# A fused attention and mixture-of-experts kernel: the first two heads' loads issued by ScalarE, and eight PSUM banks split 4 to 3 instead of 3 to 4 in the heads

## The chip, the cores and the metric

The kernel runs on one core of a Trainium2 chip. A core has a matrix engine (TensorE, PE), a vector engine (VectorE, DVE), an activation engine (ScalarE, ACT), a general engine (GpSimd, POOL), and an engine that mostly issues transfers (SyncE, SP). Each runs its own instruction list in order; they wait for each other with semaphores. SyncE, ScalarE and GpSimd can issue DMA transfers. Matmul results go to PSUM, which has eight banks of 2 KB in each of 128 partitions. The metric is the device time of one execution in microseconds.

## What is computed

One token sequence x of 4096 rows and 256 columns, in float32. Cut to what matters:

```python
xn = layernorm(x)
# attention: 16 heads of width 16, causal
q, k, v = split(xn @ c_attn_w + c_attn_b, 3)
scores = einsum('bhqd,bhkd->bhqk', q, k) / sqrt(16)
scores = where(causal, scores, -max)
attn = softmax(scores)          # heads 0 to 2: rescaled by token region
att = (attn @ v) @ c_proj_w + c_proj_b
# feed-forward: top 2 of 8 experts, at most 1280 slots an expert
h = gelu(expert_in @ w1[e])     # 256 -> 1024
y = h @ w2[e]                   # 1024 -> 256, weighted by the gates, summed
out = x + att + y
```

## The kernel before

There are five stages, one after the other. `stage_tokens` normalises x in eight chunks of 512 tokens, turns each chunk with TensorE, computes the values and router logits, and stores xn. GpSimd keeps a copy of each turned chunk (L337); VectorE and ScalarE may write a turned-chunk buffer again only after that copy (`xT_kept`, two buffers). `stage_queries` computes queries and keys, stores each as a sum of two float16 parts in DRAM (`qk_scratch`), and builds the routing lists.

`stage_experts` runs 71 blocks of 128 routed tokens. For block n GpSimd gathers 128 rows, TensorE turns them (psX, L881), VectorE copies them to `xgT` (L829), TensorE multiplies by w1 (psH, L893), ScalarE applies gelu (L857), TensorE multiplies by w2 (psY, L904), ScalarE copies the result (L863) and SyncE stores it. SyncE loads the 1 MB w1 of block n + 2 (L775) once block n's w1 matmuls are over, and the weights of consecutive blocks alternate between two buffers. SyncE's list has the load for one block and the store of another in turn. From block 4 on TensorE also computes, beside the blocks, the first row maxima of head 0 (psF, L265).

`stage_attend` does the heads. A head's operands are `qa` and `ka`, 128 partitions by 4096 in float16, double buffered by head. Partitions 0 to 49 and 64 to 113 hold the same operands twice, so that two matmuls can run in different row groups of TensorE. `load_head` (L240) fills a head's columns with eight DMAs, four per group. Rows 48 and 49 of `qa` take the negated row maxima, rows 32 to 63 and 96 to 127 of `ka` first get a constant.

A head is 36 quads: for each tile of 512 queries (qt from 7 down to 0) the blocks b of 512 keys, b = 0 to qt. The quad with b = qt is the diagonal one. Per quad TensorE computes four score blocks of 128 keys by 512 queries (psS, L1296; in a diagonal quad three units of less width), ScalarE takes their exp (`probs`, L1246), and TensorE multiplies them by the values (psO, L1318). The products of a quad are issued one quad later: after the third score of the next quad, or in a diagonal quad after all its scores. When a query tile ends, ScalarE copies psO to `oT` (L1253) before its last exp of the following quad, and SyncE stores it (L1065).

The exp needs each row's maximum beforehand. So, mixed with the quads, TensorE computes scores again in the other orientation, in 144 tiles per head of 128 queries by up to 512 keys (psM, L265, with a mask on the diagonal, L255), and VectorE reduces each to a maximum (L1175). A list made by the planner `spread` puts two to six tiles beside each quad, by their widths. Of four tiles the first stands after the first score of the quad, the second and third after the second, none after the third and one after the fourth. Twice per head the maxima are turned by TensorE in a psM bank (`turn_negm`) and copied to `mT` (L1200), and SyncE writes them to `qa` (`negm`, L1055).

`psS` has RING banks and `psM` has MAX_RING banks, used in turn; `psO` has one. A score waits (`exp_done`) for the exp that read its bank RING units before, and a tile waits (`m_done`) for the reduction of the tile MAX_RING units before. TensorE takes scores, tiles and products in one fixed order, so whatever waits holds all behind it. At the end of head h, SyncE's list has the eight loads for a part of head h + 2 ahead of the store of a query tile.

`stage_output` projects the heads' results, adds the experts' and stores.

Of the kernel before, what the change touches and what calls it, by code (L numbers as in the profile page):

```python
# [12 lines left out]
ALU = mybir.AluOpType  # L13
# [39 lines left out]
RING = 3  # L53
MAX_RING = 4
# [103 lines left out]
def build(nc, x, w_attn, b_attn, b_qk, w_proj, b_proj, w_router, w1, w2, consts, masks, out):  # L158
# [3 lines left out]
    with ctx:  # L162
# [124 lines left out]

        def stage_tokens():

            scope = ExitStack()  # L290
            with scope:
# [35 lines left out]
                @block.gpsimd  # L327
                def _(pool):
                    start_counts(pool)
                    pool.memset(ones[:], 1.0).then_inc(s_pool0, 1)  # L330
                    pool.memset(eps[:], EPS).then_inc(s_pool0, 1)
                    pool.memset(v_all[:, :, :, HD:VW], 1.0).then_inc(s_pool0, 1)
                    with pool.Fori(0, NCH // 2) as i:
                        for j in (0, 1):

                            pool.wait_ge(xT_ready[j], START + 2 * i + 2)
                            pool.tensor_copy(xT_all[:, bass.ds(2 * i + j, 1), :].rearrange("p c x -> p (c x)"),  # L337
                                             xT_st[j].rearrange("p k s -> p (k s)")).then_inc(xT_kept[j], 1)
# [405 lines left out]
        def stage_experts(loaded, late_half_loaded, aug_ones):  # L744

            scope = ExitStack()
            with scope:
# [10 lines left out]
                psF = [scope.enter_context(nc.psum_tensor(f"psF{j}", [P, CH], F32)) for j in range(FIRST_RING)]  # L758
                first_ready, first_max, mxp_clear = sem("first_ready"), sem("first_max"), sem("mxp_clear")
# [8 lines left out]
                def _(sp):  # L768
# [15 lines left out]
                    sp.wait_ge(aug_ones, START + 4)  # L784
                    load_head(sp, 0, 0, slice(S // 2, S), late_half_loaded)
                    load_head(sp, 0, 0, slice(0, S // 2), loaded[0])
# [36 lines left out]
                def _(dve):  # L823
# [14 lines left out]
                    for j in (0, 1):  # L838
                        dve.memset(ka[j][32:64, :], SHIFT_UNIT).then_inc(aug_ones, 1)
                        dve.memset(ka[j][96:128, :], SHIFT_UNIT).then_inc(aug_ones, 1)  # L840
# [11 lines left out]
                def _(act):  # L852
# [11 lines left out]

                    gelu(0, 0)
                    with act.Fori(0, NI) as i:
                        for j in (0, 1):
                            gelu(2 * i + j + 1, 1 - j)
                            y_copy(2 * i + j, i, j)
# [69 lines left out]
        def stage_attend(num, rden, den_last, side, o_stored, o_summed, raw_loaded, loaded):  # L939

            scope = ExitStack()
            with scope:  # L942
# [32 lines left out]
                FIRST_UNITS, HEAD_UNITS = 1, NTL + 2  # L975
# [70 lines left out]
                def _(sp):  # L1046
# [11 lines left out]
                    load_head(sp, 1, 1, slice(0, S), loaded[1])  # L1058
# [106 lines left out]
                def _(dve):  # L1165
# [4 lines left out]
                    def tile(n, slot, tile):  # L1170

                        i, c = tile

                        dve.wait_ge(m_ready, START + n + 1)
                        dve.tensor_reduce(mxp[:, i, c:c + 1], psM[:, slot, 0:tile_width(tile)], AX, ALU.max).then_inc(m_done, 1)  # L1175
# [33 lines left out]
                    def step(h, j, g, i):  # L1209
                        before_head = HEAD_UNITS * h + FIRST_UNITS  # L1210
                        for u in range(NQ):
# [6 lines left out]
                            for n in range(max(len(tiles), M_LINKS)):  # L1218
                                if n < len(tiles):
                                    t, _ = tiles[n]  # L1220
                                    unit = t + turns_before(u)
                                    tile(before_head + unit, max_slot(j, unit), STREAM[t])
# [44 lines left out]
                def _(pe):  # L1267
# [9 lines left out]
                    def tile(n, slot, jg, tile):  # L1277

                        pe.wait_ge(m_done, START + n + 1)
                        tile_matmuls(pe, psM[:, slot, :], jg, tile, take_group()).then_inc(m_ready, 1)  # L1280
# [51 lines left out]
                    def step(h, j, g, i):  # L1332
                        before_head = HEAD_UNITS * h + FIRST_UNITS
                        for u in range(NQ):
                            tiles = tiles_of(u, g)
                            last = back(h, j, u, 1)
                            for n in range(4):
# [11 lines left out]
                                for t, of_next in tiles[TILE_SHARE[n] * len(tiles) // 4:TILE_SHARE[n + 1] * len(tiles) // 4]:  # L1349
                                    if t == LATE_AT:  # L1350

                                        pe.wait_ge(loaded[1 - j], START + FIRST_LOAD + LOAD * i)
                                    unit = t + turns_before(u)
                                    tile(before_head + unit, max_slot(j, unit), 1 - j if of_next else j, STREAM[t])
# [133 lines left out]
        loaded, late_half_loaded, aug_ones = sems("loaded"), sem("late_half_loaded"), sem("aug_ones")  # L1488
# [29 lines left out]
```

## Time and profile before

| | |
|---|---|
| median of 3 runs | 2321.35 us (2314.86 to 2332.04) |
| the profiled execution | 2307.28 us |
| its span | 2305.7 us |
| granted TensorE clock, mean | 0.962 |

| engine | busy us | share |
|---|---|---|
| TensorE matmul | 2059.7 | 89% |
| TensorE weight load | 1087.9 | 47% |
| VectorE | 1507.8 | 65% |
| ScalarE | 1324.0 | 57% |
| GpSimd | 475.0 | 21% |

The profile records one execution. A busy share is an average over stages with different limits. In rows of the timeline a number in brackets is the idle time of the engine before the instruction, with what ended it. "psM L265" is a tile or instruction with its line. "PEld" is the load of a matmul's weights, which also shows when TensorE's queue gets to it.

### The profile page before, as it was taken

The page shows a single profiled execution, that of the slowest core. Times are in us where ns is not written, and L with a number is a line of the kernel's source. Part 1 is how long each engine was busy: PE and PEld are TensorE (multiplying, and loading weights), DVE is VectorE, ACT ScalarE, POOL GpSimd, SP SyncE. Part 2 cuts the span into 40 slices and gives each one's busy share as a digit, 9 for nine tenths or more (in the row PEclk, how much of TensorE's full clock was granted, in tenths as well). Part 3 has the DMA queues.
Part 4 walks back from the last instruction along what each step waited for, and adds up shares of the span by engine and source line. Part 5 has one row for each costly group of instructions (what it writes and reads, how often), then busy time and mean ns, then how long its engine had stood idle before and what let it go on. Part 6 is the DMA issues. An engine that isn't in the chain of part 4 may idle for free. (4 is left out here: it accounts for less than half of the span.)

```text
span 2305.7 us, 54024 instructions
## 1 busy us (share of the span) xinstructions
PE 2059.7 (89%) x15890; PEld 1087.9 (47%) x15890; DVE 1507.8 (65%) x2828; ACT 1324.0 (57%) x2547; POOL 475.0 (21%) x693
## 2 busy tenths in 40 slices
PE   6946999999999599898999998999999999999985
PEld 5426888888887133333333333333333333333324
DVE  7760112212112498898898988988989889898703
ACT  1521111111111487787787877877878778778880
POOL 1430111111110103113122130230321312214121
PEclk9968999999999799999999999999999999999998
DMA  5644555454453112212222121221221212212244
GB/s 187 211 134 125 173 165 176 165 177 164 163 178 122 38 38 69 61 51 66 64 50 68 46 73 58 48 73 52 62 62 49 73 58 48 68 55 63 51 165 117
DMA packets 121208, 222.81 MB, mean 97 GB/s; under 512 B 19558, under 2 KB 58902, under 8 KB 120678
## 3 DMA queue, kind: packets, MB, share of 16 engines
q1 hardware_dynamic: 99750, 179.54, 23.5%
q0 software_dynamic: 16608, 35.28, 7.5%
q10 hardware_dynamic: 4576, 4.47, 0.6%
q8 instruction: 156, 2.56, 0.5%
q14 instruction: 118, 0.97, 0.1%
HBM read 158.80 MB, written 73.27 MB: 101 GB/s over the span
## 5 line engine op out<-in xcount | busy, mean ns | idle before, releaser
L1175 DVE TENSOR_REDUCE mxp<-psM 128x1 f32<-128x512 f32 (+2 forms) x2181 | 1241.5, 636 | 174.4 <-PE psM L265 88.6
L1246 ACT ACTIVATE probs<-psS 128x512 f32<-128x512 f32 (+1 forms) x2192 | 1118.1, 598 | 301.8 <-PE psS L1296 277.5
L1296 PE MATMUL psS<-qa,ka 50*128 50x512 f16 (+3 forms) x2304 | 683.4, 372 | 105.3 <-ACT probs L1246 54.9
L265 PE MATMUL psM<-ka,qa 48*128 48x512 f16 (+2 forms) x2181 | 617.4, 369 | 35.2 <-DVE mxp L1175 33.3
L1318 PE MATMUL psO<-probs,vh 128*32 128x512 f32 (+2 forms) x5056 | 592.2, 549 | 0.7 <-ACT probs L1246 0.7
L1296 PEld LDWEIGHTS psS<-qa,ka 50*128 50x128 f16 x2304 | 175.0, 94 | 560.9 <-ACT probs L1246 474.2
L265 PEld LDWEIGHTS psM<-ka,qa 48*128 48x128 f16 x2181 | 177.7, 94 | 245.3 <-DVE mxp L1175 199.8
L893 PE MATMUL psH<-xgT,w_now 128*128 128x128 f32 x2272 | 275.0, 280 | 19.8 <-issue 19.8
L893 PEld LDWEIGHTS psH<-xgT,w_now 128*128 128x128 f32 x2272 | 262.4, 194 | 33.4 <-issue 31.4
L836 DVE TENSOR_REDUCE mxp<-psF 128x1 f32<-128x512 f32 (+2 forms) x123 | 74.1, 641 | 228.0 <-PE psF L265 170.5
L1318 PEld LDWEIGHTS psO<-probs,vh 128*32 128x32 f32 x5056 | 128.2, 109 | 138.5 <-issue 101.8
L829 DVE COPY xgT<-psX 128x256 f32<-128x256 f32 x71 | 30.1, 424 | 243.7 <-PE psX L881 243.7
L1155 POOL COPY vh<-v_all 128x544 f32 x14 | 9.4, 671 | 731.7 <-PE psO L1318 731.7
L863 ACT COPY wv<-psY 128x256 f32<-128x256 f32 x71 | 26.4, 372 | 192.0 <-PE psY L904 192.0
L857 ACT ACTIVATE hT<-psH 128x1024 f32<-128x1024 f32 x36 | 36.8, 1023 | 170.2 <-PE psH L893 170.2
L255 PE MATMUL psS<-maskT,identb 64*128 64x128 bf16 (+3 forms) x1024 | 133.5, 225 | 0.0
L1373 POOL DMA_DIRECT2D o_scratch<-o_scratch x102 | 85.9, 961 | 222.5 <-DMA o_scratch<-o_scratch 120.5
L904 PE MATMUL psY<-w_sb,hT 128*128 x576 | 130.4, 379 | 0.2 <-ACT wv L863 0.2
L255 PE MATMUL psM<-maskS,identb 64*128 64x128 bf16 x968 | 127.9, 219 | 0.0
L904 PE MATMUL psY<-w_sb,wqk 128*128 x560 | 126.7, 379 | 0.0
L904 PEld LDWEIGHTS psY<-w_sb,hT 128*128 128x128 f32 x576 | 106.6, 190 | 13.4 <-issue 0.4
L857 ACT ACTIVATE wqk<-psH 128x1024 f32<-128x1024 f32 x35 | 35.8, 1024 | 129.9 <-PE psH L893 129.9
(150 smaller groups left out, 1322.5 us busy)
## 6 DMA issues: line engine op xcount, KB each, us to landing
w_now<-w SPq DMA_DIRECT2D x71, 1024.0 KB, 4.9
o_scratch<-oT SPq DMA_DIRECT2D x128, 256.0 KB, 3.9
o_scratch<-o_scratch POOLq DMA_DIRECT2D x45, 256.0 KB, 4.0
y_scratch<-wv SPq DMA_DIRECT2D x71, 128.0 KB, 1.7
w_sb<-w SPq DMA_DIRECT2D x8, 1024.0 KB, 6.1
qa<-qk_scratch SPq DMA_DIRECT2D x116, 64.0 KB
ka<-qk_scratch SPq DMA_DIRECT2D x116, 64.0 KB
w_sb<-x SPq DMA_DIRECT2D x8, 512.0 KB, 5.2
```

The lines of the kernel that those rows point to most:

```text
L255: ins = pe.matmul(out_at, identb[a][half, :], mask[a][half, cols], start=False, stop=(a == 1), tile_position=(r, 0))
L265: ins = pe.matmul(out_at[:, 0:w], qa[j][rows, i * P:(i + 1) * P], ka[j][rows, c * CH:c * CH + w], start=True, stop=not diagonal, tile_posi ...
L829: dve.tensor_copy(xgT[j][:], psX[:, 0:D].rearrange("p (k t) -> p k t", k=KD)).then_inc(xgT_ready, 1)
L836: dve.tensor_reduce(mxp[:, i, c:c + 1], psF[t % FIRST_RING][:, 0:tile_width(FIRST_TILES[t])], AX, ALU.max).then_inc(first_max, 1)
L857: act.activation(hT[j], psH[j][:], ACT.Gelu).then_inc(hT_ready, 1)
L893: ins = pe.matmul(psH[j][:, c, :], w1_now[j][:, k, c * P:(c + 1) * P], xgT[j][:, k, :], start=(k == 0), stop=(k == KD - 1))
L904: ins = pe.matmul(psY[:, 0:D], hT[j][:, k, :], w2_sb[:, bass.ds(expert, 1), k, :].rearrange("p e d -> p (e d)"), start=(k == 0), stop=(k = ...
L1175: dve.tensor_reduce(mxp[:, i, c:c + 1], psM[:, slot, 0:tile_width(tile)], AX, ALU.max).then_inc(m_done, 1)
L1246: act.activation(probs[u % 2][:, m, 0:w], psS[:, n % RING, 0:w], ACT.Exp).then_inc(exp_done, 1)
L1296: ins = pe.matmul(out_at[:, col:col + w], ka[j][rows, kb * P:(kb + 1) * P], qa[j][rows, (qt + 1) * CH - w:(qt + 1) * CH], start=True, stop ...
L1318: ins = pe.matmul(psO[32 * group:32 * group + 32, lo:hi], vh[j][:, 4 * b + kb, :], probs[u % 2][:, m, at:at + hi - lo], start=(b == 0), st ...
L1373: pool.dma_start(o_dram[bass.ds(h, 1), first:end, cols].rearrange("h r s -> (h r) s"), o_dram[bass.ds(h, 1), 32 * g + first:32 * g + end, ...
```

## The change

It has three parts.

1. The constants in `ka` are written by GpSimd in `stage_tokens`, behind its three first memsets and ahead of the copies of turned chunks, and no longer by VectorE at the start of the experts.
2. The loads of heads 0 and 1 leave SyncE. ScalarE issues them: the late half of head 0 ahead of its first gelu, the early half of head 0 after the copy of block 1, and the two halves of head 1 after those of blocks 2 and 3. ScalarE's loop over blocks starts at block 4.
3. In the heads psS has four banks and psM three (before: three and four). A head's 146 tile units don't divide by three, so one unit per head is skipped: the last tile counts for two on both semaphores.

```diff
-RING = 3
-MAX_RING = 4
+RING = 4
+MAX_RING = 3
...
                     pool.memset(v_all[:, :, :, HD:VW], 1.0).then_inc(s_pool0, 1)
+                    pool.wait_ge(s_pool0, START + 3)
+                    for n, (j, r) in enumerate(((0, 32), (0, 96), (1, 32), (1, 96))):
+                        pool.memset(ka[j][r:r + 32, :], SHIFT_UNIT).then_inc(aug_ones, 1)
+                        pool.wait_ge(aug_ones, START + n + 1)
                     with pool.Fori(0, NCH // 2) as i:
...
                     load_w1(0, 0)
                     load_w1(1, 1)
-                    sp.wait_ge(aug_ones, START + 4)
-                    load_head(sp, 0, 0, slice(S // 2, S), late_half_loaded)
-                    load_head(sp, 0, 0, slice(0, S // 2), loaded[0])
                     with sp.Fori(0, NI - 1) as i:
...
-                    for j in (0, 1):
-                        dve.memset(ka[j][32:64, :], SHIFT_UNIT).then_inc(aug_ones, 1)
-                        dve.memset(ka[j][96:128, :], SHIFT_UNIT).then_inc(aug_ones, 1)
                     dve.memset(mxp[:], -3.0e38).then_inc(mxp_clear, 1)
...
+                    act.wait_ge(aug_ones, START + 4)
+                    load_head(act, 0, 0, slice(S // 2, S), late_half_loaded)
                     gelu(0, 0)
-                    with act.Fori(0, NI) as i:
+                    for n in range(HEADS_LOADED):
+                        gelu(n + 1, (n + 1) % 2)
+                        y_copy(n, n // 2, n % 2)
+                        if n == 1:
+                            load_head(act, 0, 0, slice(0, S // 2), loaded[0])
+                        if n > 1:
+                            load_head(act, 1, 1, slice((n - 2) * S // 2, (n - 1) * S // 2), loaded[1])
+                    with act.Fori(HEADS_LOADED // 2, NI) as i:
...
-                FIRST_UNITS, HEAD_UNITS = 1, NTL + 2
+                PAD = -(NTL + 2) % MAX_RING
+                FIRST_UNITS, HEAD_UNITS = 1, NTL + 2 + PAD
...
-                    load_head(sp, 1, 1, slice(0, S), loaded[1])
                     negm(0, 0, late=True)
...
-                        dve.tensor_reduce(mxp[:, i, c:c + 1], psM[:, slot, 0:tile_width(tile)], AX, ALU.max).then_inc(m_done, 1)
+                        dve.tensor_reduce(mxp[:, i, c:c + 1], psM[:, slot, 0:tile_width(tile)], AX, ALU.max).then_inc(m_done, 1 + skipped)
...
-                        tile_matmuls(pe, psM[:, slot, :], jg, tile, take_group()).then_inc(m_ready, 1)
+                        tile_matmuls(pe, psM[:, slot, :], jg, tile, take_group()).then_inc(m_ready, 1 + skipped)
```

The order on two engines shows parts 1 and 2. SyncE at the start of the experts: w_now is a w1 buffer, y_scratch the experts' result. Before, from the second w1 load on (the second group of eight loads of the sixteen is left out):

```order
L775 DMA w_now<-w 128x2x1024
L244 DMA qa<-qk_scratch 32x1x2048
L245 DMA qa<-qk_scratch 16x2048
L246 DMA ka<-qk_scratch 32x1x2048
L248 DMA ka<-qk_scratch 16x2048
L787 UNCONDITIONAL_BRANCH
L787 ISA
L771 TENSOR_LOAD expert_of
L771 ISA x2
L775 ISA
L775 DMA w_now<-w 128x2x1024
```

and of the change, from the second w1 load on:

```order
L782 DMA w_now<-w 128x2x1024
L791 UNCONDITIONAL_BRANCH
L791 ISA
L778 TENSOR_LOAD expert_of
L778 ISA x2
L782 ISA
L782 DMA w_now<-w 128x2x1024
L787 ISA
L787 DMA y_scratch<-wv 128x256
```

The four rows of head loads, which occur four times before, are gone between the w1 loads of blocks 1 and 2. ScalarE in the same stage, where hT and wqk are the two buffers of gelu results; of the change, from the gelu of block 2:

```order
L858 ACTIVATE hT<-psH 128x1024
L864 COPY wv<-psY 128x256
L244 DMA qa<-qk_scratch 32x1x2048
L245 DMA qa<-qk_scratch 16x2048
L246 DMA ka<-qk_scratch 32x1x2048
L248 DMA ka<-qk_scratch 16x2048
L244 DMA qa<-qk_scratch 32x1x2048
L245 DMA qa<-qk_scratch 16x2048
L246 DMA ka<-qk_scratch 32x1x2048
L248 DMA ka<-qk_scratch 16x2048
L858 ACTIVATE wqk<-psH 128x1024
L864 COPY wv<-psY 128x256
```

Eight loads now stand between the copy of a block and the next gelu, after blocks 1, 2 and 3; eight more stand ahead of the first gelu. In the heads TensorE's order is the same in both kernels. It is shown for two quads, with the semaphores that are waited for, as it is before:

```order
L1296 MATMUL psS<-qa,ka 128x512 [waits exp_done]
L265 MATMUL psM<-ka,qa 128x512 [waits m_done]
L1296 MATMUL psS<-qa,ka 128x512 [waits exp_done]
L265 MATMUL psM<-ka,qa 128x512 [waits m_done] x2
L1296 MATMUL psS<-qa,ka 128x512 [waits exp_done]
L1318 MATMUL psO<-probs,vh 32x512 [waits o_copied,exp_done]
L1318 MATMUL psO<-probs,vh 32x512 x3
L1296 MATMUL psS<-qa,ka 128x512 [waits exp_done]
```

Nothing moves there; what changes is how far back the awaited exp and reduction lie.

## Rows read from the trace of the kernel before

**Rows 1.** Stretches: busy us by engine (PE, PEld, DVE, ACT, POOL), clock, DMA share, GB/s.

```profile
751.00:774.00 23.00, 0.00 (x0) 0.00 (x0) 0.00 (x0) 0.00 (x0) 6.66 (x10) 0.50 0.19 68
775.00:2240.00 1465.00, 1350.27 (x11488) 497.20 (x11484) 1258.17 (x2337) 1160.52 (x2305) 321.03 (x478) 0.98 0.23 61
```

**Rows 2.** Timeline, start of the experts: start, us, engine, line, operation.

```profile
152.64 3.47 DVE L839 MEMSET ka<- 32x4096 f16 x1 [1.18 <-PEq L472]
...
160.52 0.69 PE L881 MATMUL psX<-cst,xg 128*128 128x128 f32 x2 [9.90 <-DMA xg<-xn_scratch,gidx]
...
170.70 8.86 PE L893 MATMUL psH<-xgT,w_now 128*128 128x128 f32 x64
...
180.22 3.28 SPq L248 DMA_DIRECT2D ka<-qk_scratch  x1
...
184.74 0.42 SPq L775 DMA_DIRECT2D w_now<-w  x1
...
201.20 5.46 PE L893 MATMUL psH<-xgT,w_now 128*128 128x128 f32 x32 [17.97 <-issue]
```

**Rows 3.** Timeline, start of the heads.

```profile
746.51 0.73 SPq L244 DMA_DIRECT2D qa<-qk_scratch  x1
...
751.23 2.51 SPq L1055 DMA_DIRECT2D qa<-mT  x4
...
774.77 0.60 PE L1296 MATMUL psS<-qa,ka 50*128 50x512 f16 x1 [25.22 <-DMA qa<-mT]
```

**Rows 4.** Timeline in the heads, a window of four tiles.

```profile
1205.30 1.06 PE L1318 MATMUL psO<-probs,vh 128*32 128x512 f32 x8
...
1206.72 2.07 ACT L1246 ACTIVATE probs<-psS 128x512 f32<-128x512 f32 x4 [0.32 <-PE psS L1296]
...
1207.37 0.09 PEld L1296 LDWEIGHTS psS<-qa,ka 50*128 50x128 f16 x1 [0.53 <-ACT probs L1246]
```

**Rows 5.** Timeline in the heads, weight loads and VectorE, a window of five tiles.

```profile
1176.55 0.16 PEld L1318 LDWEIGHTS psO<-probs,vh 128*32 128x32 f32 x8
1177.54 0.09 PEld L1296 LDWEIGHTS psS<-qa,ka 50*128 50x128 f16 x1 [0.84 <-ACT probs L1246]
...
1178.75 0.09 PEld L265 LDWEIGHTS psM<-ka,qa 48*128 48x128 f16 x1 [0.66 <-DVE mxp L1175]
...
1179.15 0.16 PEld L1318 LDWEIGHTS psO<-probs,vh 128*32 128x32 f32 x8 [0.23 <-ACT probs L1246]
...
1178.00 1.89 DVE L1175 TENSOR_REDUCE mxp<-psM 128x1 f32<-128x512 f32 x3 [0.35 <-PE psM L265]
```

**Rows 6.** Timeline, product groups of one head: first and last of 32, and two.

```profile
1154.08 0.16 PEld L1318 LDWEIGHTS psO<-probs,vh 128*32 128x32 f32 x8 [0.23 <-issue]
...
1195.88 0.16 PEld L1318 LDWEIGHTS psO<-probs,vh 128*32 128x32 f32 x8 [0.23 <-issue]
1198.45 0.16 PEld L1318 LDWEIGHTS psO<-probs,vh 128*32 128x32 f32 x8
...
1229.20 0.58 PEld L1318 LDWEIGHTS psO<-probs,vh 128*32 128x32 f32 x12 [0.23 <-issue]
```

**Rows 7.** Timeline, GpSimd and VectorE in the token stage.

```profile
3.32 1.00 POOL L332 MEMSET v_all<- 128x512 f32 x1
...
26.66 0.68 DVE L377 COPY w_sb<-psT 128x512 f32<-128x512 f32 x1
```

**Rows 8.** Groups of the whole span; waits of 867 to 2148; DMA issues.

```profile
L1175 DVE TENSOR_REDUCE mxp<-psM 128x1 f32<-128x512 f32 (+2 forms) x2181 | 1241.5, 636 | 174.4 <-PE psM L265 88.6 <-PE psM L255 74.8 <-DVE mT L1200 3.2
...
PEld psS L1296 <- ACT probs L1246: 399.6, 565, 3.6
...
PEld psM L265 <- DVE mxp L1175: 181.8, 341, 0.8
...
w_now<-w SPq DMA_DIRECT2D x71, 1024.0 KB, 4.9
```

**Rows 9.** Timeline at a boundary between heads.

```profile
1148.95 0.58 ACT L1253 COPY oT<-psO 128x512 f32<-128x512 f32 x1 [3.28 <-DMA o_scratch<-oT]
...
1150.09 0.59 PE L1296 MATMUL psS<-qa,ka 50*128 50x512 f16 x1 [2.66 <-ACT probs L1246]
```

More of the change, by code:

```diff
@@ L286, in build @@
         w2_loaded = sem("w2_loaded")
+        aug_ones = sem("aug_ones")
         def stage_tokens():
@@ L758, in stage_experts @@
                 psF = [scope.enter_context(nc.psum_tensor(f"psF{j}", [P, CH], F32)) for j in range(FIRST_RING)]
+                HEADS_LOADED = 4
                 first_ready, first_max, mxp_clear = sem("first_ready"), sem("first_max"), sem("mxp_clear")
@@ L1168, in _, with tile @@
                     dve.sem_inc(m_done, MAX_RING)
-                    def tile(n, slot, tile):
+                    def tile(n, slot, tile, skipped=0):
                         i, c = tile
                         dve.wait_ge(m_ready, START + n + 1)
-                        dve.tensor_reduce(mxp[:, i, c:c + 1], psM[:, slot, 0:tile_width(tile)], AX, ALU.max).then_inc(m_done, 1)
+                        dve.tensor_reduce(mxp[:, i, c:c + 1], psM[:, slot, 0:tile_width(tile)], AX, ALU.max).then_inc(m_done, 1 + skipped)
                     def finish(n, late, tiles, part):
@@ L1221, in step @@
                                     unit = t + turns_before(u)
-                                    tile(before_head + unit, max_slot(j, unit), STREAM[t])
+                                    tile(before_head + unit, max_slot(j, unit), STREAM[t], PAD if t == NTL - 1 else 0)
                                 if n < M_LINKS and u == EARLY_OVER + 1:
@@ L1275, in take_group, with tile @@
                         return GROUPS[taken[0] % 2]
-                    def tile(n, slot, jg, tile):
+                    def tile(n, slot, jg, tile, skipped=0):
                         pe.wait_ge(m_done, START + n + 1)
-                        tile_matmuls(pe, psM[:, slot, :], jg, tile, take_group()).then_inc(m_ready, 1)
+                        tile_matmuls(pe, psM[:, slot, :], jg, tile, take_group()).then_inc(m_ready, 1 + skipped)
                     def scores(h, j, u, g):
@@ L1350, in step @@
                                     if t == LATE_AT:
-                                        pe.wait_ge(loaded[1 - j], START + FIRST_LOAD + LOAD * i)
+                                        pe.wait_ge(loaded[1 - j], START + FIRST_LOAD + LOAD * i + (0 if j else FIRST_LOAD))
                                     unit = t + turns_before(u)
-                                    tile(before_head + unit, max_slot(j, unit), 1 - j if of_next else j, STREAM[t])
+                                    tile(before_head + unit, max_slot(j, unit), 1 - j if of_next else j, STREAM[t],
+                                         PAD if t == NTL - 1 else 0)
                             unit = done_in(u + 1, g) - 1 if u + 1 < NQ else None
@@ L1487, in build @@
         stage_queries()
-        loaded, late_half_loaded, aug_ones = sems("loaded"), sem("late_half_loaded"), sem("aug_ones")
+        loaded, late_half_loaded = sems("loaded"), sem("late_half_loaded")
         stage_experts(loaded, late_half_loaded, aug_ones)
```

## The prediction

> **What bounds the kernel now.** The busy shares of the page only say that TensorE is the fullest engine, so I went on to the table by stretches [rows 1]. It shows a hole, 751 to 774, without any TensorE work, and one long stretch, the heads, 775 to 2240, where TensorE, VectorE and ScalarE are each over 79% busy. The timeline at the start of the experts [rows 2] and of the heads [rows 3] shows two more holes and what fills none of them. The heads' own timeline came last, since an average over three nearly full engines hides which one is waited for.
>
> First hole [rows 2]: four VectorE memsets run back to back from 152.64, 3.47 each, and the xgT copy that the first expert matmuls need stands behind them. The first turned tile is in PSUM at 161.2, the matmuls start at 170.70. Second hole: SyncE issues sixteen head loads (one of the last, at 180.22, is held 3.28) and only then, at 184.74, the w1 load of block 2, whose matmuls start at 201.20 after 17.97 idle. Third hole [rows 3]: SyncE issues head 1's eight loads from 746.51 and behind them the negated maxima (qa<-mT) at 751.23. The first scores wait for these until 774.77. In that time the DMA moves 68 GB/s with its engines 0.19 busy [rows 1].
>
> The heads. I call the time from the start of one product group (psO) to that of the next a window. There are 36 per head, each with four scores and B row-maximum tiles. [Rows 4] show a plain one with B = 4: products at 1205.30, 1.00 later the fourth score, its exp from 1206.72, and the third score of the next quad waits for that exp until 1207.37. The loop is products 1.00, score to exp 0.42, exp 0.52 (2.07 for four), to the waiting score 0.13, from there to the products 0.32: 2.39. Three score banks decide it. [Rows 5] show a window with B = 5: products 1176.55, first tile beside the score at 1177.54, VectorE starts on it at 1178.00 and takes 0.63, the fifth tile goes out at 1178.75 after a wait for VectorE, products at 1179.15: 2.60. The fifth tile waits for the first: four tile banks decide it. The windows from 1154.08 to 1229.20 are 31 and take 75.12, 2.42 each [rows 6].
>
> **The change, part by part.** *Memsets to GpSimd.* The first expert matmuls can start some 9.4 earlier. I take 8, for ScalarE's eight loads now run beside the first two w1 loads. On GpSimd the memsets stand ahead of the xT copies. Their price isn't in the trace: VectorE needs 3.47 for one [rows 2], GpSimd 1.00 for an eighth of the elements per partition [rows 7], so one lies between 3.47 and 8.0 and the four end between 18 and 36. The first xT copy must be done at 26.66, when VectorE turns the third chunk [rows 7]. Ended at 18 they cost nothing, at 36 some 10. I take 2, nearer the lower end, as half of that GpSimd row may be its short scattered runs.
>
> *Loads on ScalarE.* The hole of 17.97 goes, since w1 of block 2 no longer stands behind sixteen loads. The bytes remain. One whole head took from 746.51 until nearly 774.77 at 68 GB/s [rows 1, 3], so a half takes some 13, and three halves now drain beside blocks 1 to 6. A w1 load goes out some 6 ahead of its matmuls and lands in a median of 4.9 [rows 8], so about 1 is spare. Were each of five loads 2.6 late, 1.6 of it would show: 8. Bounds: 0 if they don't disturb each other, 35 if w1 waits out three halves. ScalarE issues eight loads in about 5 (746.51 to 751.23 on SyncE [rows 3]) between y_copy and the next gelu. TensorE needs that gelu only after the following block's w1 matmuls, so I take nothing for it, unless the queue fills as in the 3.28 of [rows 2]. Experts together: -8 -18 +8 = -18, between -26 and +9.
>
> In [rows 1] the DMA engines are 0.19 busy while head 1 is loaded. The Trainium skill, "DMA: Bandwidth & Descriptors", section "Why a DMA increments its semaphore by 16 and not by 1", says that a transfer whose slowest dimension is 2 runs on two of the sixteen engines; by that rule, the trace agrees. Its section "Issuing engines are not separate DMA queues" speaks against this part: to issue from another engine saves issue time only. By it the sum would be at the upper bound, some 27 worse.
>
> *Start of the heads.* The maxima stand behind nothing, go out at 749.9 (where SyncE's last head load now stands), take 2.51 to issue and about 2 to land: 754.5 instead of 774.77, -20. Head 1's loads must be long done, and are, over 500 earlier. Bounds -16 and -22.
>
> *Score banks 3 to 4.* The third score no longer waits for the exp of the score before it in the ring; the products still do. Loop: 1.00 + 0.42 + 0.52 + 0.13 = 2.07 where nothing else decides. Between heads the 137 units leave the last unit and the next head's first in one bank. That wait lies in front of a longer one, which both kernels have: the copy of psO waits 3.28 for a store that SyncE issues behind eight loads [rows 9].
>
> *Tile banks 4 to 3.* Now the fourth tile waits for the first, as the fifth does in [rows 5]: 1.00 + 0.46 + 0.63 + 0.12 + 0.40 = 2.60 for B = 4. Each further tile adds one reduction, about 0.61 (between the 0.57 of 1241.5 over 2181 [rows 8] and the 0.63 of [rows 5]). Before a diagonal quad its masked last scores lie between tile and products: about +0.19 (2.57 against 2.39, 1195.88 to 1198.45 [rows 6]). Behind a diagonal quad the products are 0.3 shorter, so VectorE's own work decides, 4 x 0.61 = 2.44, about as before.
>
> B follows from the planner's list: the tiles after the fourth score, and those of the next quad before its third. Of the 31 windows 17 have B = 4 and are not behind a diagonal: 12 at 2.60 and 5 at 2.79, 45.2. Five have B = 5, some with narrow tiles: 15.1. Five have B = 3: 2.10 each, 10.5. Four have B = 4 behind a diagonal: 9.8. In two the transpose of the maxima takes a bank too: +0.6 together. Sum 81.2 against 75.12: +6.1 per head. At the boundary the third score (1150.09 [rows 9]) drops out ahead of the products, -0.5. I take +5.5 per head. Fifteen heads have all their tiles: +82. In the last head tiles end after six windows, and 0.2 less in some 25 is -5. Bounds per head: +2.5 (only the 12 plain windows pay, 0.21 each) and +7.
>
> VectorE is busy 1241.5 on tiles [rows 8], some 82 per head, and a head takes 91.5 (1465 [rows 1] over 16). It could not have followed windows of 2.07 anyway: four reductions are 2.44. Faster scores buy little where VectorE is full, and a bank less costs there at once.
>
> **Sum.** +2 -18 -20 +82 -5 = +41 on the profiled execution's own 2307.3: 2348. The median of the runs shown is 2321.35, 14 above, so I predict 2362.
>
> **Rivals.**
> *A: faster, the score banks decide everywhere.* If VectorE's backlog at a product group were long enough that the fourth tile's bank came free in time, windows would fall to VectorE's own work: about -5 per head, -75 -36 -5: 2205. For it: the score loads wait 399.6 for exp, the tile loads 181.8 for VectorE [rows 8]. Against it: when the last tile goes out the backlog is three reductions less 0.12, 1.71, and to the next tile's reduction are 0.40 + 1.00 + 0.46 = 1.86. It decides once that is below 1.71. 8%.
> *B: no change.* Only the plain windows pay: +38 -36 -5: 2318. For it: a window takes 2.42 in the mean now, more than the loop of 2.39, so VectorE's backlog already carries over from one to the next. Against it: [rows 5]. 23%.
> *C: loads collide.* ScalarE is held by its full queue and w1 comes late for six blocks by 5 each: +22: 2384. 11%.
> *D: GpSimd's memsets hold VectorE.* Its casts and tensor_scalars of the first chunk wait for three memsets of 4: +12: 2374. Nothing in the profile speaks for it. 5%.
> The Trainium skill, "SBUF — State Buffer", section "Who interferes with whom", has this lock for VectorE's two-port casts; no run here shows it yet.
> *Forecast*, the tile bank costs more than all else gives: 53%.
>
> **Chances.** A measurement of this kernel tells about 1% from no change, 23: 2298 to 2345. The forecast's own range is 2340 to 2395 (7 x 15 with -31 at the top, 4 x 15 with -41 at the bottom); C and D lie inside it. B adds 2305 to 2340. The range 2308 to 2395 leaves out A and the ends of the others, some 0.15. Slower by over 1%: C, D and nearly all of the forecast, 0.66; within 1%: B and the rest, 0.26; faster: A, 0.08.
>
> **What will show it.** Right: plain windows with B = 4 at 2.60 and with B = 3 at about 2.1; waits of psM loads for VectorE far over 181.8, of psS loads for exp far under 399.6; first expert matmul near 162, block 2 near 175, first score near 755. Wrong: windows with B = 4 still at 2.4 (A, B), gaps before the w1 matmuls of blocks 3 to 7 (C), longer xT chunks (D). The size hangs on the 0.40 from last tile to products: at 0.20 the heads cost 2.5 less each.

## The result, and the profile after

| | before | changed |
|---|---|---|
| median (range) | 2321.35 (2314.86 to 2332.04) | 2356.52 (2355.60 to 2364.37) |
| profiled execution's own time | 2307.3 | 2364.37 |
| its span | 2305.7 | 2362.2 |

The ratio is 1.016, 95% interval 1.012 to 1.020: slower by over 1%. Measured once more, the changed kernel took 2365.73 (1.0205, interval 1.0187 to 1.0224). The predicted 2362 lies between the two. The profiled execution of before was a short one of its kernel and that of after the longest of three, so the spans stand 56.5 apart where the medians stand 35 apart. What follows explains the 56.5; the sum of the prediction was +41.

| stretch | before | after | measured | predicted |
|---|---|---|---|---|
| until the first expert matmuls | 170.70 | 172.30 | +1.6 | -6 |
| from there to the first score | 604.1 | 583.3 | -20.8 | -30 |
| first score to first products | 3.9 | 4.5 | +0.6 | 0 |
| heads 0 to 14 | 1388.2 | 1464.5 | +76.3 | +82 |
| head 15, first to last products | 81.9 | 78.3 | -3.6 | -5 |
| behind them | 57.0 | 59.3 | +2.3 | 0 |

**Token stage and first expert blocks.** The timeline of after, GpSimd and VectorE near 4 and TensorE from 170 on:

```profile
4.46 14.27 POOL L337 MEMSET ka<- 32x4096 f16 x4
8.76 10.43 DVE L374 TENSOR_SCALAR w_sb<-w_sb,mv,rstd 128x256 f32<-128x256 f32 x4
24.67 1.38 DVE L374 TENSOR_SCALAR w_sb<-w_sb,mv,rstd 128x256 f32<-128x256 f32 x4
...
170.47 0.69 PE L891 MATMUL psX<-cst,xg 128*128 128x128 f32 x2 [12.94 <-DMA xg<-xn_scratch,gidx]
172.30 9.34 PE L903 MATMUL psH<-xgT,w_now 128*128 128x128 f32 x64
...
185.15 3.73 PE L903 MATMUL psH<-xgT,w_now 128*128 128x128 f32 x32
...
206.40 5.84 PE L903 MATMUL psH<-xgT,w_now 128*128 128x128 f32 x32 [6.60 <-issue]
...
230.13 5.93 PE L903 MATMUL psH<-xgT,w_now 128*128 128x128 f32 x32 [6.70 <-issue]
...
242.15 3.81 PE L903 MATMUL psH<-xgT,w_now 128*128 128x128 f32 x32 [2.03 <-issue]
```

The four GpSimd memsets take 3.57 each, nearly what VectorE's did [rows 2]. But four tensor_scalar of VectorE that run meanwhile take 10.43, against 1.38 for the same four sixteen microseconds later. One by one, the first three take 2.92, 3.67 and 3.68, and each ends 0.15 behind the end of a memset; the fourth starts when the memsets are over and takes 0.40. The token stage is late by about 9 from there, and the last of it reaches the experts as 6.9 (VectorE's last operation on the routing lists, tokens<-psB, starts at 158.15 instead of 151.24). The 9.4 of VectorE's memsets [rows 2] are gone: between the first turned tile and the matmuls there are 1.8, where there were 10.2. All of that gain went into the late token stage and a gather some 3 longer. ScalarE's loads run beside the first weights too: block 0's w1 takes 12.0 from issue to landing, 5.1 before, and lands at 171.66, just ahead of the matmuls at 172.30.

Block 2 starts at 185.15 instead of 201.20: the hole of 17.97 is gone. Then blocks 4, 6 and 7 wait for their w1, and behind the two longer waits 32 matmuls take 5.8 to 5.9 instead of 3.73. The table by stretches has the granted clock there, first behind the idle time, then a block later:

```profile
206.00:210.00 4.00, 3.60 (x17) 3.63 (x18) 0.00 (x0) 0.00 (x0) 0.00 (x0) 0.50 0.26 77
...
216.00:219.00 3.00, 3.00 (x30) 3.00 (x29) 0.00 (x0) 0.33 (x1) 0.00 (x0) 1.00 0.38 126
```

That is 1.2 GHz after 6.60 idle, and 2.4 GHz again a block later. By block 8 the timeline stands at 250.01, against 248.49 before: nothing is left of the 16. The issuing rows of the same stretch:

```profile
194.93 0.38 SPq L782 DMA_DIRECT2D w_now<-w  x1
...
201.65 2.00 ACTq L248 DMA_DIRECT2D ka<-qk_scratch  x1
201.72 0.38 SPq L782 DMA_DIRECT2D w_now<-w  x1
...
204.46 3.79 ACTq L245 DMA_DIRECT2D qa<-qk_scratch  x1
...
218.13 0.38 SPq L782 DMA_DIRECT2D w_now<-w  x1
...
220.60 5.72 ACTq L245 DMA_DIRECT2D qa<-qk_scratch  x1
...
228.90 1.02 ACT L858 ACTIVATE wqk<-psH 128x1024 f32<-128x1024 f32 x1 [12.57 <-issue]
...
231.70 0.38 SPq L782 DMA_DIRECT2D w_now<-w  x1
```

The weights of one block and the loads of a half head go out together, and ScalarE itself is held in the issue of a load for up to 5.72, with the gelu behind it. The weights end the waits. The w1 loads of blocks 4, 6 and 7 go out at 194.93, 218.13 and 231.70 and land after 11.4, 11.9 and 10.4, each within 0.1 of the start of its matmuls; the median before was 4.9 [rows 8]. ScalarE's hold comes in at block 7. SyncE's list has the store of block 4 ahead of that w1 load, and the copy for this store stands behind the held gelu and runs only at 229.82.

**Start of the heads.** SyncE issues the negated maxima with nothing ahead of them; [rows 3] had 25.22 here:

```profile
751.93 2.52 SPq L1066 DMA_DIRECT2D qa<-mT  x4
755.64 0.61 PE L1306 MATMUL psS<-qa,ka 50*128 50x512 f16 x1 [3.99 <-DMA qa<-mT]
```

**The heads.** Table by stretches (the columns of [rows 1]) of 1465 us among them, VectorE's group and the waits of the whole span, then the timeline of two windows, of four tiles and of three:

```profile
760.00:2225.00 1465.00, 1301.70 (x11017) 478.50 (x11018) 1265.05 (x2311) 1120.60 (x2176) 301.74 (x450) 0.98 0.21 54
```
```profile
L1185 DVE TENSOR_REDUCE mxp<-psM 128x1 f32<-128x512 f32 (+2 forms) x2181 | 1264.2, 638 | 205.8 <-PE psM L255 95.4 <-PE psM L265 85.1 <-DVE mT L1210 4.7
```
```profile
PEld psM L265 <- DVE mxp L1185: 358.9, 619, 0.9
PEld psS L1306 <- ACT probs L1256: 271.7, 313, 1.8
```
```profile
766.25 0.16 PEld L1328 LDWEIGHTS psO<-probs,vh 128*32 128x32 f32 x8 [0.23 <-ACT probs L1256]
...
768.45 0.09 PEld L265 LDWEIGHTS psM<-ka,qa 48*128 48x128 f16 x1 [0.64 <-DVE mxp L1185]
...
768.78 0.16 PEld L1328 LDWEIGHTS psO<-probs,vh 128*32 128x32 f32 x8 [0.23 <-ACT probs L1256]
...
770.85 0.16 PEld L1328 LDWEIGHTS psO<-probs,vh 128*32 128x32 f32 x8 [0.36 <-ACT probs L1256]
```

The waits here are those of heads 1 to 14 (856 to 2225). The weight loads of the tiles now wait 358.9 for VectorE (181.8 in [rows 8]) and those of the scores 271.7 for exp (399.6). VectorE's own work per tile is unchanged, 638 against 636 ns [rows 8]: it does no more, it is waited for more. The fourth tile's weights are held until 768.45 and the products follow 0.33 later; that window is 2.52 long, and the next one, of three tiles, 2.07.

Means over heads 1 to 14 of the times between product groups (each mean over 56 to 168 windows):

| windows of a head | before | after | forecast |
|---|---|---|---|
| B = 4, plain (12) | 2.33 | 2.63 | 2.60 |
| B = 4 before a diagonal (5) | 2.57 | 2.76 | 2.79 |
| B = 4 behind a diagonal (4) | 2.47 | 2.39 | 2.45 |
| B = 5 (5), sum | 12.74 | 15.09 | 15.1 |
| B = 3 (5) | 2.39 | 2.07 | 2.10 |
| 31 windows | 75.3 | 80.4 | 81.2 |
| all 36 | 92.6 | 97.8 | |

The plain windows of before are not one kind. Five of the twelve take 2.39 and then 2.60, a loss of 0.21. Three, which end at a group of twelve products, take 1.96 and then 2.57, a loss of 0.61.

**Last head.** Its windows are shorter, 2.07 for 2.39, and 8.9 are gained by its last product group but one. The last group then comes after a gap of 7.53:

```profile
2290.18 2.01 SPq L1075 DMA_DIRECT2D o_scratch<-oT  x1
...
2294.80 2.44 SPq L1404 DMA_DIRECT2D rden<-rden_scratch  x2
...
2301.80 0.59 ACT L1263 COPY oT<-psO 128x512 f32<-128x512 f32 x1 [5.25 <-DMA o_scratch<-oT]
...
2302.94 1.94 PE L1328 MATMUL psO<-probs,vh 128*32 128x512 f32 x8 [6.02 <-ACT probs L1256]
```

ScalarE's copy of the outputs waits for an earlier store of oT, which SyncE issues among the loads of v_all and rden for the end. Faster windows reach this store before it is done.

### The profile page after: what moved, and what is told of

Read it like the earlier page. It is cut to its first block and busy times, and to the rows that moved or that the text cites. A ratio compares the mean times of both kernels' runs of the same rounds, so it can differ in the third digit from the quotient of the medians.

```text
span 2362.2 us, 54073 instructions
## 1 busy us (share of the span) xinstructions
PE 2075.7 (88%) x15890; PEld 1090.3 (46%) x15890; DVE 1528.2 (65%) x2824; ACT 1349.3 (57%) x2547; POOL 489.5 (21%) x697
## 5 line engine op out<-in xcount | busy, mean ns | idle before, releaser
L1185 DVE TENSOR_REDUCE mxp<-psM 128x1 f32<-128x512 f32 (+2 forms) x2181 | 1264.2, 638 | 205.8 <-PE psM L255 95.4
L1256 ACT ACTIVATE probs<-psS 128x512 f32<-128x512 f32 (+1 forms) x2192 | 1135.2, 591 | 323.8 <-PE psS L1306 269.3
L265 PE MATMUL psM<-ka,qa 48*128 48x512 f16 (+2 forms) x2181 | 667.1, 371 | 124.0 <-DVE mxp L1185 117.7
L1306 PE MATMUL psS<-qa,ka 50*128 50x512 f16 (+3 forms) x2304 | 673.8, 373 | 29.8 <-issue 18.1
L265 PEld LDWEIGHTS psM<-ka,qa 48*128 48x128 f16 x2181 | 179.7, 94 | 430.3 <-DVE mxp L1185 389.1
L1306 PEld LDWEIGHTS psS<-qa,ka 50*128 50x128 f16 x2304 | 169.3, 94 | 389.0 <-ACT probs L1256 319.7
L255 PE MATMUL psM<-maskS,identb 64*128 64x128 bf16 x968 | 133.5, 222 | 0.0
```

What stands on the lines that cost most here:

```text
L255: ins = pe.matmul(out_at, identb[a][half, :], mask[a][half, cols], start=False, stop=(a == 1), tile_position=(r, 0))
L265: ins = pe.matmul(out_at[:, 0:w], qa[j][rows, i * P:(i + 1) * P], ka[j][rows, c * CH:c * CH + w], start=True, stop=not diagonal, tile_posi ...
L1256: act.activation(probs[u % 2][:, m, 0:w], psS[:, n % RING, 0:w], ACT.Exp).then_inc(exp_done, 1)
L1306: ins = pe.matmul(out_at[:, col:col + w], ka[j][rows, kb * P:(kb + 1) * P], qa[j][rows, (qt + 1) * CH - w:(qt + 1) * CH], start=True, stop ...
```

## The experiments

**The two halves of the change apart.** e1 keeps the banks of before (RING 3, MAX_RING 4, no PAD) and takes the rest of the change; e2 is before with only the banks changed.

```diff
 e1, against the changed kernel:
-RING = 4
-MAX_RING = 3
+RING = 3
+MAX_RING = 4
-                PAD = -(NTL + 2) % MAX_RING
+                PAD = 0
 e2, against before:
-RING = 3
-MAX_RING = 4
+RING = 4
+MAX_RING = 3
 and PAD and skipped, as in the change
```

> The changed kernel with three score banks and four tile banks as before (and no skipped unit): only the loads by ScalarE and the memsets on GpSimd are left of the change. If the parts add up, the first scores of the heads start near 755 instead of 774.8, the heads' windows are those of before (31 windows 75.3), and the whole is about 19 faster than before: 2302, ratio 0.992. If the collision of loads in blocks 3 to 7 came from something in the banks, the gaps of some 6.6 before two blocks' w1 matmuls would be gone and it would be some 35 faster.

> The kernel before with four score banks and three tile banks, loads and memsets as before. If the banks alone cost what the heads show, head period goes from 92.5 to 97.6 (15 times 5.1), the last head gives back about 4: 2321 + 73 = 2394, ratio 1.031. If part of the heads' extra time came from the loads, it is less, and the windows of four tiles are nearer 2.4.

e1: 2300.33, ratio 0.992 (0.989 to 0.994). e2: 2385.7, ratio 1.029 (1.026 to 1.032). Both as expected, and the product, 1.021, is near the higher of the two measurements of the changed kernel, 1.016 and 1.0205. In e1 the 31 windows of a head take 75.4, as before; in e2 80.4, as after. So the banks cost about 67. The loads, together with the memsets on GpSimd, gain about 19, and all of it at the start of the heads: the gaps of blocks 4, 6 and 7 stand in e1 too (7.03, 6.13 and 1.76 idle).

**Which bank does it.** e3 is e2 with three banks for scores; one bank stands unused.

```diff
-RING = 4
+RING = 3
```

> As the run with the banks alone, but with three score banks too, so one PSUM bank stays unused: the tile bank is taken away and nothing given. Theory (the fourth tile waits for the first): plain windows with four tiles stay at 2.60, windows with five at 3.0, and only those with three go back from 2.07 to 2.39; about 2 more per head, last head 9 more: near 2430, ratio 1.047. Rival (the fourth score bank itself disturbs the heads, for instance through the order in which banks are freed): windows with four tiles return to 2.4 and the time to 2321.

2418.62, ratio 1.044 (1.041 to 1.047). The waits behind the weight loads of e3, whole span:

```profile
L265 PEld LDWEIGHTS psM<-ka,qa 48*128 48x128 f16 x2181 | 180.0, 94 | 431.5 <-DVE mxp L1176 393.9 <-issue 3.5
L1297 PEld LDWEIGHTS psS<-qa,ka 50*128 50x128 f16 x2304 | 172.4, 94 | 492.1 <-ACT probs L1247 405.6 <-issue 30.3 <-DMA qa<-mT 25.7
```

The same rows of after have 389.1 and 319.7. The plain window is 2.63 and the five B = 5 windows take 15.1 with three tile banks, whether the scores have three or four. The fourth score bank moves only the windows that tiles don't bind: B = 3 from 2.39 to 2.07. It is worth 33 (2418.6 - 2385.7), the fourth tile bank, beside three for scores, 100 (2418.6 - 2319.0).

**What in the tile bank is waited for.** e7 is the changed kernel with shorter reductions.

```diff
-dve.tensor_reduce(mxp[:, i, c:c + 1], psM[:, slot, 0:tile_width(tile)], AX, ALU.max)
+dve.tensor_reduce(mxp[:, i, c:c + 1], psM[:, slot, 0:tile_width(tile) // 2], AX, ALU.max)
```

> The changed kernel, but VectorE's row-maximum reads only the first half of the columns of each tile of scores; this leaves out the maximum over half of the keys, and nothing else. Each reduction then takes some 0.33 us instead of 0.64. Theory (with three banks for row maxima a window waits for the chain of one bank: matmuls, reduction, and the wakes between): the plain window of four tiles falls from 2.63 by the reduction's share in one chain, to about 2.25, and the 31 windows of a head from 80.4 to about 71. Rival (the window is VectorE's work in sum, four reductions, and not the chain of a bank): it falls to TensorE's own 2.07 and the 31 windows to 65. Time by the theory some 2355 - 15.5 x 9.5 = 2208, by the rival 2355 - 15.5 x 15 = 2120.

2241.24, ratio 0.965 (0.959 to 0.971). VectorE's group of the full-width tiles between 775 and 2240, first in after, then in e7:

```profile
L1185 DVE TENSOR_REDUCE mxp<-psM 128x1 f32<-128x512 f32 x1799 | 1119.8, 682 | 159.1 <-PE psM L265 80.3 <-PE psM L255 57.5 <-DVE mT L1210 1.6
```
```profile
L1185 DVE TENSOR_REDUCE mxp<-psM 128x1 f32<-128x256 f32 x1796 | 653.9, 418 | 510.9 <-PE psM L265 426.8 <-PE psM L255 81.8 <-DVE mT L1210 1.6
```

One reduction is shorter by 0.26, four by 1.06. The common plain window went from 2.60 to 2.33, so by 0.27: one reduction of the four is in the loop. VectorE is idle three times as long and the window still isn't at 2.07. That is the chain of one bank, not VectorE's work in sum. The size was off (2208 expected): a reduction of half the columns isn't half as long, and the 31 windows fell to 73.1 instead of 71.

**GpSimd's memsets.** e4 is the changed kernel with the constants written by VectorE inside a wait of the query stage.

```diff
-pool.wait_ge(s_pool0, START + 3)
-for n, (j, r) in enumerate(((0, 32), (0, 96), (1, 32), (1, 96))):
-    pool.memset(ka[j][r:r + 32, :], SHIFT_UNIT).then_inc(aug_ones, 1)
-    pool.wait_ge(aug_ones, START + n + 1)
+if m == 6:
+    for j in (0, 1):
+        dve.memset(ka[j][:, :], SHIFT_UNIT).then_inc(aug_ones, 1)
-act.wait_ge(aug_ones, START + 4)
+act.wait_ge(aug_ones, START + 2)
```

> The changed kernel, but the constants in ka are written by VectorE in the query stage, where it waits 11.5 for a TensorE result, with one memset over all 128 partitions per buffer instead of four on GpSimd in the token stage. Theory (GpSimd's memsets hold VectorE's tensor_scalars: four took 10.43 instead of 1.38): these take 1.4 again, the token stage is 9 shorter, the two memsets of 3.5 hide in the wait: 8 faster than the changed kernel, 2348. Rival (the delay of the token stage has another source, or the query stage absorbs it anyway): within 2 of 2356.

2355.33, ratio 1.016 (1.014 to 1.018): not apart from the changed kernel's 1.016, though its trace has the first products at 753.31 instead of 760.09. So both were measured again, side by side.

> The changed kernel itself, once more, as the standard for the run below that moves only the constants of ka: 2356 us, ratio 1.0165.

> The changed kernel with the constants of ka written by VectorE in the query stage, once more, beside the changed kernel. Theory (the four tensor_scalar of VectorE held during GpSimd's memsets push the whole program by 6 to 9 us): 7 us under the changed kernel of the same call, ratio 1.0135. Rival (some later wait gives the gain back, the experts' weights above all): within 2 us of the changed kernel, ratio 1.016.

2365.73, ratio 1.0205 (1.0187 to 1.0224), against 2351.53, ratio 1.0147 (1.0129 to 1.0166). In e4 the four operations are short again, though they are the same instructions at the same place:

```profile
8.90 1.38 DVE L370 TENSOR_SCALAR w_sb<-w_sb,mv,rstd 128x256 f32<-128x256 f32 x4
...
136.32 3.47 DVE L682 MEMSET ka<- 128x4096 f16 x1 [0.80 <-issue]
```

The memsets on GpSimd cost something. The lengthening is plain in every trace; how much of it reaches the end isn't settled. The first pair of medians, not measured side by side, differs by 1 and the second pair by 14, and the first products of the profiled executions by 6.8 and 12.4. In e4 the first expert matmuls, at 165.77, again follow the landing of block 0's w1, at 165.06, which took 11.9: ScalarE's loads cost something there also without the memsets.

**Why the loads are slow.** [Rows 1] had the DMA engines 0.19 busy in a stretch in which the whole kernel waited for them. e5 is the kernel before, e6 the changed one, with each load cut into pieces of one part of 16 partitions, so that none has an outer dimension of 2.

```diff
-eng.dma_start(qa[j][r:r + 2 * HD, cols], qk_dram[0, 0:2, f, cols])
-eng.dma_start(qa[j][r + 2 * HD:r + 3 * HD, cols], qk_dram[0, 0, f, cols])
-eng.dma_start(ka[j][r:r + 2 * HD, cols],
-              qk_dram[1, 0:1, f, cols].to_broadcast([2, HD, cols.stop - cols.start]))
-eng.dma_start(ka[j][r + 2 * HD:r + 3 * HD, cols], qk_dram[1, 1, f, cols])
+for p, part in ((0, 0), (1, 1), (2, 0)):
+    eng.dma_start(qa[j][r + p * HD:r + (p + 1) * HD, cols], qk_dram[0, part, f, cols])
+for p, part in ((0, 0), (1, 0), (2, 1)):
+    eng.dma_start(ka[j][r + p * HD:r + (p + 1) * HD, cols], qk_dram[1, part, f, cols])
```

> The kernel before with one edit: each load of load_head is cut into pieces of 16 partitions (the same bytes, issued by the same engine at the same places), instead of pieces whose outermost dimension is 2. Theory (the loads of heads are slow because a DMA with an outermost dimension of 2 is spread over two of the 16 DMA engines): the 17.97 us of idle TensorE ahead of the second expert block shrinks to under 4, the wait of the first score for qa (25.2 us) to under 5, the DMA share of the stretch ahead of the heads rises from 0.1 for a much shorter time. Sum about -14 to -18 and -18 to -22: 2282 us, ratio 0.984. Rival (the time of a load hangs on its bytes or on the queue's order, not on its shape): both holes stay within 2 us, ratio 1.00. Second rival (more DMAs to issue hold SP's queue): the holes grow, ratio 1.01.

> The changed kernel with the same edit in load_head (pieces of 16 partitions, twice the number of DMAs). Theory (the 16 us that the experts had won by block 2 are given back in blocks 4, 6 and 7 because weights queue behind slow loads on two DMA engines): the idle times of 5.8 to 6.7 us ahead of blocks 4, 6 and 7 fall under 2, the experts end some 12 to 15 us earlier, and with the last products' gap smaller the sum is 2355 - 16 = 2339, ratio 1.008. Rival (ACT is held at the issue of its loads, whatever their shape, and the gelu behind it comes late): the gaps stay or grow with twice the issues, ratio 1.016 to 1.02.

e5: 2281.65, ratio 0.983 (0.976 to 0.989). e6: 2338.16, ratio 1.008 (1.005 to 1.010). Block 2 and the first score of e5, and the stretch ahead of that score:

```profile
187.03 6.72 PE L892 MATMUL psH<-xgT,w_now 128*128 128x128 f32 x32 [4.78 <-issue]
...
750.82 0.61 PE L1295 MATMUL psS<-qa,ka 50*128 50x512 f16 x1 [13.07 <-DMA qa<-mT]
```
```profile
731.00:754.00 23.00, 5.00 (x26) 2.17 (x24) 5.56 (x13) 4.19 (x8) 8.43 (x15) 0.61 0.65 92
```

And blocks 4, 5 and 6 of e6:

```profile
203.21 3.81 PE L902 MATMUL psH<-xgT,w_now 128*128 128x128 f32 x32 [1.28 <-issue]
213.09 5.25 PE L902 MATMUL psH<-xgT,w_now 128*128 128x128 f32 x32 [2.39 <-issue]
224.41 3.81 PE L902 MATMUL psH<-xgT,w_now 128*128 128x128 f32 x32 [2.12 <-issue]
```

The 2282 expected of e5 was met, but its two parts weren't, so the sum is right by luck. 17.97 idle became 4.78, where under 4 was expected, and 25.22 became 13.07, where under 5 was. In the profiled executions e5 is 25.7 shorter than before, 24 of it ahead of the first products; the rest of the 35 between the medians is that the profiled execution of before was a short one.

The main point stands: the waits shrank, and the DMA engines are 0.65 busy instead of 0.19 with more DMAs to issue, not fewer. With bytes, issuing engine and place the same, the shape of a load set its time. In the changed kernel the waits ahead of blocks 4 to 7 fell from 15.3 in sum to 5.8, and block 7 starts at 232.22 instead of 242.15. The rival, that ScalarE is held whatever the shape, falls: its longest row of issues there is 2.57, of three DMAs. The waits did not all fall under 2, as expected: block 5 waits 2.39 and block 6 2.12. Over half of the wait at the heads remained in e5, since the maxima still stand behind head 1's loads. The Trainium skill, "DMA: Bandwidth & Descriptors", section "Why a DMA increments its semaphore by 16 and not by 1", has a copy spread over as many engines, up to 16, as divide its slowest dimension; by that rule the loads of 32 partitions, whose slowest dimension is 2, go from 2 engines to 16, and the trace agrees in direction.

**A better version.** e8 has the loads on ScalarE in pieces, e4's memsets, and the banks of before. e9 is e5 with e4's memsets: the loads stay on SyncE. e12 is e8 once more, measured side by side with e9.

> The changed kernel's loads of heads 0 and 1 on ACT, but in pieces of 16 partitions, the constants of ka written by VectorE in the query stage, and the banks of the kernel before (three for scores, four for row maxima). Theory: the time of loads alone (ratio 0.992), less 8 us for the token stage and 12 to 15 us for the expert blocks 4 to 7: 2300 - 22 = 2278, ratio 0.982. Rival (the expert blocks are bound by the weights' own transfers, and what the first blocks win is given back whatever the loads do): 2292, ratio 0.988.

> The kernel before (loads of heads on SP at their old places, banks three and four) with the loads in pieces of 16 partitions and the constants of ka written by VectorE in the query stage. Theory (once the loads are fast, the engine that issues them matters little): the 2282 of the split alone less the 9.4 us of memsets ahead of the experts: 2273 us, ratio 0.980, within 4 us of the version that issues them on ACT. Rival (SP's loads still stand ahead of the weights, and the gain ahead of the experts is lost at the second block): 2281, ratio 0.984.

> The version with split loads on ACT, constants of ka in the query stage and the banks of the kernel before, once more: 2270 us, ratio 0.980. If the engine that issues the loads matters once they are split, this stands 5 us or more below the version with the loads on SP; if not, within 4 us.

e8: 2269.68, ratio 0.980 (0.972 to 0.988). Side by side, e9: 2270.77, 0.981 (0.977 to 0.985), and e12: 2257.49, 0.974 (0.972 to 0.976). So the loads on ScalarE, at their earlier time, are still worth some 13, where under 4 was expected. The size is not firm: e8 is the same kernel as e12 and took 12 more. First score of e9, then of e12:

```profile
741.00 0.60 PE L1297 MATMUL psS<-qa,ka 50*128 50x512 f16 x1 [12.77 <-DMA qa<-mT]
```
```profile
735.11 0.61 PE L1304 MATMUL psS<-qa,ka 50*128 50x512 f16 x1 [4.00 <-DMA qa<-mT]
```

5.9 of the difference stand there. The Trainium skill, "DMA: Bandwidth & Descriptors", section "Issuing engines are not separate DMA queues", would have moving an issue save issue time only. In the experts the trace agrees: e12 reaches the experts' last matmuls 2.9 later than e9. At the heads I read the gain as that of the earlier time, not of the other engine, though no run parts the two: head 1's loads are done long before, so the small transfer of maxima has no others ahead of it. Another 8 lie in heads 0 to 14, most of it in three windows at each change of heads, which take 0.66 less in sum in e12; the cause is open.

## Why the prediction was right or wrong

- *Tile banks 4 to 3, score banks 3 to 4.* Right, in mechanism and size: +5.1 per head for the +5.5, each kind of window of after within 0.06 of its forecast. The working did not know that some plain windows took 1.96 before; its sum holds since it took all of before as one number, 75.12. e2 and e3 show that the tile bank takes and the score bank gives, e7 that one reduction of the bank's chain is in the loop. Rival A, that VectorE's backlog would hide the lost bank, fell with the plain windows at 2.63. Rival B fell too: it needed only the plain windows to pay, and B = 5 pays 2.35 per head in sum, the three plain windows of 1.96 another 1.8. The planner's list gave each window's B, and with it the sign.
- *Start of the heads, -20.* Right: from the issue of the maxima to the first score there are 3.7 instead of 23.5, a gain of 19.8. That the first score is at 755.64 for "near 755" is luck. The number leaves out what the prediction itself gives the stages before, +2 and -18; with them it would be 739. It fits because those stages gained nothing: the maxima go out at 751.93, before at 751.23.
- *Memsets to GpSimd, +2.* Wrong. The step counted only when GpSimd would be free for its copies, and there it was too careful: 3.57 each, the low end. What it gave 5% as rival D is what happened: three operations of VectorE stood for about one memset each, +9 in the token stage, +6.9 at the experts. They were tensor_scalars; the casts came after the last memset. The Trainium skill, "SBUF — State Buffer", section "Who interferes with whom", has this lock between GpSimd and VectorE, held for a whole instruction; the trace agrees, and the rule had deserved more than 5%. "Nothing in the profile speaks for it" was no evidence against it: in the kernel before, GpSimd's copies of turned chunks, 1.04 each, all fall beside VectorE's batch_norm_stats or beside nothing, never beside a tensor_scalar.
- *Experts, -8 -18 +8.* The -18 came: block 2 starts 16 earlier, and 17.7 earlier counted from the first matmuls. The -8 did not arrive, though the 9.4 of memsets are gone: the token stage is 6.9 late, the gather 3 longer, and block 0's w1 lands 7 slower. So the first matmul, "near 162", and block 2, "near 175", missed by 10. The +8 was mis-sized: the collision took all 16 back. The step spread the lateness over five loads at 2.6 each, while in the trace two loads are some 7 late, those of blocks 4 and 6, each with a half head's loads going out beside it. Each of the two gaps also leaves TensorE's clock low for the next matmuls, another 2 per block. And nothing was taken for a held ScalarE, since TensorE doesn't need the gelu so soon. TensorE doesn't, but SyncE's list needs the copy behind it, and so block 7's w1 went out late. Rival C, given 11%, has this mechanism. It had six blocks late by 5, 30 in all, where the trace has three, 15.3 idle in sum and 4 of slow matmuls: the cost lies between the forecast's 8 and C's 30.
- *Last head, -5.* Measured -3.6 and +2.3 behind it. The windows gained 8.9; the wait for the store of oT took 5.3 of that back. The prediction had named the store only as a cover between heads.
- *Sum.* +41 against +56.5 in the traces, 15.5 too low: what lies before the first score was 17 too low, heads 0 to 14 were 6 too high, the rest 4 to 5 too low. The 2362 is nearer than its sum, and that is luck: the profiled execution of after lies 8 above its own median and that of before 14 below. In the sum itself 6 too much for the heads hides a part of the 17 that were missing ahead of them.

## What to carry to other kernels

Where two rings share the banks, write down for each period which bank's chain is the longest, and count how many periods have that shape; a bank taken from the chain that is nearly the longest costs at once, and one given elsewhere pays only in the other periods. Before moving slow transfers to another engine or an earlier time, ask why they are slow: here a different split of the same bytes was worth 35, where moving them with the memsets on GpSimd was worth 19, and split, moved and the memsets in a wait of VectorE 47 and 60 in two measurements. An idle engine is not a free place for a long write: GpSimd's memsets held three operations of VectorE for as long as they ran. And where an engine can be held, follow what stands behind it in other engines' lists as well.

## What the runs showed of the hardware

- Four GpSimd memsets (32 partitions, 4096 f16) took 14.27, VectorE's four of the same shape 3.47 each. While they ran, four VectorE tensor_scalar of 128x256 f32 took 10.43 instead of 1.38, three of them until a memset ended; VectorE's four batch_norm_stats beside the first memset took 1.41, as before. A VectorE memset of 128 partitions took 3.47 too, so one does what two of 32 did.
- While a head's loads with outer dimension 2 ran, the DMA engines were 0.19 busy at 68 GB/s; in pieces of 16 partitions 0.65 busy at 92 GB/s, other traffic included. Beside such loads a 1 MB w1 load took 10.4 to 12.0 to land, against a median of 4.9.
- An engine that issues a DMA can be held in the issue itself: up to 5.72 in one row for ScalarE.
- An execution can lose TensorE's clock near the end. In the profiled run of e1 the last head ran from 2180 on at a granted clock of 0.50 (1.2 GHz) although TensorE was busy almost throughout; in that of before it was 1.00 (2.4 GHz). In the 40 ahead, 2140 to 2180, TensorE was busy 36.07 and the clock 0.85 in the mean. First e1, then before:

```profile
2180.00:2262.00 82.00, 77.43 (x365) 18.54 (x365) 0.25 (x1) 47.64 (x93) 11.62 (x15) 0.50 0.40 127
```
```profile
2190.00:2249.00 59.00, 48.78 (x382) 15.77 (x386) 3.35 (x1) 50.03 (x101) 14.31 (x20) 1.00 0.49 165
```

The plain windows there were 3.69 instead of 2.39 and that execution took 2311.38, where four of the other five of e1 took 2296 to 2302. What sets it off is open.
